# Dense inputs' part of a recommender's first top layer: computed once in the front instead of in each group

### What does this kernel compute?

```python
e = jnp.stack([tbl_f[ids[:, f]] for f in range(39)], axis=1)   # (1024, 39, 16)
Xi = X0 = e
for W, b in ((W0, b0), (W1, b1), (W2, b2)):                    # 128 rows each
    Xi = einsum('hjk,bjd,bkd->bhd', W.reshape(128, 39, -1), X0, Xi) + b[None, :, None]
    res.append(Xi.sum(axis=2))
z = concatenate(res, axis=1)                                   # (1024, 384)
h = concatenate([z, dense_ctx], axis=1)                        # (1024, 400)
h = maximum(h @ W_top1 + b_top1, 0)                            # (1024, 512)
h = maximum(h @ W_top2 + b_top2, 0)                            # (1024, 256)
y = h @ W_top3
```

### What was edited?

The dense inputs of all 1024 samples (16x1024) and their weights (16x512) are loaded in the front into buffers that the main loop uses later. Eight matmuls make the dense part of the first top layer for all samples, ScalarE adds the layer's bias on the way out of PSUM, and eight DMAs store the 2 MB in DRAM. In each group the padded dense product is gone; 256 KB of the stored part are loaded, and VectorE adds them to the other sums. ScalarE then applies the ReLU on SBUF data in one instruction. `top1` moves from step 12 to 11, the ReLU from 13 to 14, `top2` from 15 to 16. The zero padding and its two memsets go.

```diff
+        dense = terms[1][1][0:D, 0:B // H, :].rearrange("p u h -> p (u h)")
+        wt1_dense = terms[1][1][0:D, B // H:B // H + 4, :].rearrange("p u h -> p (u h)")
+        staged = ([terms[0][i][:, u:u + 4, :] for i in range(2) for u in (8, 12, 16)]
+                  + [terms[1][0][:, u:u + 4, :] for u in (0, 4)])
...
+        def dense_bank(k):
+            return (parts[4], ps_x1, ps_misc)[k % 3]
...
+            sp.dma_start(dense, t["dense"]).then_inc(s_densein, 16)
+            sp.dma_start(wt1_dense, t["wt1_dense"]).then_inc(s_densein, 16)
+            sp.dma_start(bt1[:], t["bt1"]).then_inc(s_densein, 16)
...
+            for k in range(8):
+                sp.wait_ge(s_densecopy, k + 1)
+                sp.dma_start(h1_rows[:, k // 2, k % 2 * COLS:(k % 2 + 1) * COLS], staged[k]).then_inc(s_densestored, 16)
...
-                        sp.wait_ge(s_h1, g)
-                    sp.dma_start(dense[0:D, :], t["dense"][:, g * GROUP:(g + 1) * GROUP]).then_inc(s_dense, 16)
+                        sp.wait_ge(s_h1sum, g)
+                    else:
+                        sp.wait_ge(s_densestored, 16 * 8)
+                    sp.dma_start(h1_dense[:], h1_rows[:, :, g * GROUP:(g + 1) * GROUP]).then_inc(s_dense, 16)
...
-                act.wait_ge(s_h1, g + 1)
-                for i in range(4):
-                    act.activation(h1[:, i, :], ps_top[:, i * GROUP:(i + 1) * GROUP], ACT.Relu,
-                                   bias=bt1[:, i:i + 1]).then_inc(s_h1out, 1)
+                act.wait_ge(s_h1sum, g + 1)
+                act.activation(h1[:], h1[:], ACT.Relu).then_inc(s_h1out, 1)
 
             def store_last_h1():
                 for i in range(4):
-                    act.wait_ge(s_h1part, i + 1)
-                    act.activation(h1[:, i, :], last_bank(i)[:, 0:GROUP], ACT.Relu,
-                                   bias=bt1[:, i:i + 1]).then_inc(s_h1out, 1)
+                    act.wait_ge(s_h1sum, GROUPS + i)
+                    act.activation(h1[:, i, :], h1[:, i, :], ACT.Relu).then_inc(s_h1out, 1)
...
+            for k in range(8):
+                act.wait_ge(s_densesum, k + 1)
+                act.activation(staged[k], dense_bank(k)[:].rearrange("p (u h) -> p u h", h=H), ACT.Identity,
+                               bias=bt1[:, k // 2:k // 2 + 1]).then_inc(s_densecopy, 1)
...
+            act.wait_ge(s_densestored, 16 * 8)
...
-                        if blk == 1 and s == 13:
+                        if blk == 1 and s == 14:
...
+            def add_dense(g):
+                dve.wait_ge(s_h1, g + 1)
+                dve.wait_ge(s_dense, 16 * (g + 1))
+                if g:
+                    dve.wait_ge(s_h2, g)
+                dve.tensor_tensor(h1[:], ps_top[:].rearrange("p (i b) -> p i b", i=4), h1_dense[:],
+                                  ALU.add).then_inc(s_h1sum, 1)
...
+            def add_last_dense():
+                dve.wait_ge(s_dense, 16 * GROUPS)
+                for i in range(4):
+                    dve.wait_ge(s_h1part, i + 1)
+                    dve.tensor_tensor(h1[:, i, :], last_bank(i)[:, 0:GROUP], h1_dense[:, i, :],
+                                      ALU.add).then_inc(s_h1sum, 1)
...
-            dve.memset(dense[:], 0.0).then_inc(s_zeroed, 1)
-            dve.memset(wt1_dense[:], 0.0).then_inc(s_zeroed, 1)
...
+                    if g and blk == 1 and s == 12:
+                        add_dense(g - 1)
...
+            add_last_dense()
...
-                    pe.wait_ge(s_dense, 16 * (g + 1))
                 out = ps_top[:, i * GROUP:(i + 1) * GROUP]
                 for k in range(3):
-                    pe.matmul(out, wt1[:, k, i * P:(i + 1) * P], z_top[:, k, :], start=(k == 0), stop=False)
-                ins = pe.matmul(out, wt1_dense[:, i * P:(i + 1) * P], dense[:], start=False, stop=True)
+                    ins = pe.matmul(out, wt1[:, k, i * P:(i + 1) * P], z_top[:, k, :], start=(k == 0), stop=(k == 2))
...
-                    if k == 1:
-                        pe.wait_ge(s_dense, 16 * (g + 1))
-                    else:
-                        pe.wait_ge(s_ztop, 2 * g + (1 if k == 0 else 2))
-                    if k == 3:
+                    pe.wait_ge(s_ztop, 2 * g + (1 if k == 0 else 2))
+                    if k == 0:
+                        pe.wait_ge(s_acc, acc_count(NB - 1, 1, DVE_CHUNKS[-1], len(FIELDS[DVE_CHUNKS[-1]]) - 1, 1))
+                    if k == 2:
                         pe.wait_ge(s_z2out, g + 1)
                     for i in range(4):
-                        if k == 1 and i == 0:
-                            pe.wait_ge(s_acc, acc_count(NB - 1, 1, DVE_CHUNKS[-1], len(FIELDS[DVE_CHUNKS[-1]]) - 1, 1))
-                        rows, weights = ((dense[:], wt1_dense) if k == 1 else
-                                         (z_top[:, (0, None, 1, 2)[k], :], wt1[:, (0, None, 1, 2)[k], :]))
-                        ins = pe.matmul(last_bank(i)[:, 0:GROUP], weights[:, i * P:(i + 1) * P], rows,
-                                        start=(k == 1), stop=(k == 3))
-                        if k == 3:
+                        ins = pe.matmul(last_bank(i)[:, 0:GROUP], wt1[:, k, i * P:(i + 1) * P], z_top[:, k, :],
+                                        start=(k == 0), stop=(k == 2))
+                        if k == 2:
                             ins.then_inc(s_h1part, 1)
 
             def top2_last():
                 for k in range(4):
-                    pe.wait_ge(s_h1out, 4 * (GROUPS - 1) + k + 1)
+                    pe.wait_ge(s_h1out, GROUPS + k)
                     for i, bank in enumerate((ps_top, ps_misc)):
                         ins = pe.matmul(bank[:, 0:GROUP], wt2[:, k, i * P:(i + 1) * P],
...
+            pe.wait_ge(s_densein, 16 * 3)
+            for k in range(8):
+                if k >= 3:
+                    pe.wait_ge(s_densecopy, k - 2)
+                pe.matmul(dense_bank(k)[:], wt1_dense[:, k // 2 * P:(k // 2 + 1) * P],
+                          dense[:, k % 2 * COLS:(k % 2 + 1) * COLS], start=True, stop=True).then_inc(s_densesum, 1)
...
-                        if blk == 1 and s == 12:
+                        if blk == 1 and s == 11:
                             for i in range(4):
                                 top1(g - 1, i)
-                        if blk == 1 and s == 15:
+                        if blk == 1 and s == 16:
                             for i in range(2):
                                 top2(g - 1, i)
...
-            top1_last((1, 0))
+            top1_last((0,))
             z2(g, range(NF))
-            top1_last((2, 3))
+            top1_last((1, 2))
```

More of the change, by code:

```diff
@@ L142, in build @@
         wt1 = sb("wt1", [P, 3, 512])
-        wt1_dense = sb("wt1_dense", [P, 512])
         wt2 = sb("wt2", [P, 4, 256])
@@ L149, in build @@
         ids = sb("ids", [P, GROUPS, NF], I32)
+        h1_rows = nc.dram_tensor("h1_dense_rows", (P, 4, B), F32, kind="Internal").ap()
         x0_rows = nc.dram_tensor("x0_rows", (GROUPS, NF + SHIFTS, GCOLS), F32, kind="Internal").ap()
@@ L173, in build @@
         z_top = sb("z_top", [P, 3, GROUP])
-        dense = sb("dense", [P, GROUP])
+        h1_dense = sb("h1_dense", [P, 4, GROUP])
         h1 = sb("h1", [P, 4, GROUP])
@@ L231, in build @@
         s_z2out = sem("z2_stored")
-        s_dense = sem("dense_loaded")
+        s_dense = sem("h1_dense_loaded")
+        s_densein = sem("dense_operands_loaded")
+        s_densesum = sem("dense_products_done")
+        s_densecopy = sem("dense_products_copied")
+        s_densestored = sem("dense_products_stored")
+        s_h1sum = sem("h1_summed")
         s_h1 = sem("h1_done")
@@ L381, in _ @@
             sp.dma_start(wt3[:], t["wt3"]).then_inc(s_top_w, 16)
-            sp.dma_start(bt1[:], t["bt1"]).then_inc(s_top_w, 16)
             sp.dma_start(bt2[:], t["bt2"]).then_inc(s_top_w, 16)
-            sp.wait_ge(s_zeroed, 2)
-            sp.dma_start(wt1_dense[0:D, :], t["wt1_dense"]).then_inc(s_top_w, 16)
+            for k in range(8):
+                sp.wait_ge(s_densecopy, k + 1)
+                sp.dma_start(h1_rows[:, k // 2, k % 2 * COLS:(k % 2 + 1) * COLS], staged[k]).then_inc(s_densestored, 16)
             for k in range(CHUNKS0):
@@ L806, in _ @@
             for n in range(NB):
+                g, blk = divmod(n, BLOCKS)
                 more = n + 1 < NB
@@ L997, in top2 @@
                 if i == 0:
-                    pe.wait_ge(s_h1out, 4 * (g + 1))
+                    pe.wait_ge(s_h1out, g + 1)
                 for k in range(4):
@@ L1033, in _ @@
                 stay_warm(1)
-            pe.wait_ge(s_top_w, 16 * 7)
-            pe.wait_ge(s_zeroed, 4)
+            pe.wait_ge(s_top_w, 16 * 5)
+            pe.wait_ge(s_zeroed, 2)
             for n in range(NB):
```

### What did one profiled run look like?

How to read it: one execution, slowest core, us unless ns; L and a number is a source line. 1 busy time by engine, 2 the same in 40 slices (tenths; PEclk the granted TensorE clock), 3 DMA queues, 4 the chain that set the end, 5 groups by cost and what they waited for, 6 DMA issues and landing times.

```text
span 1278.9 us, 24088 instructions
## 1 busy us (share of the span) xinstructions
PE 1225.0 (96%) x6899; PEld 1010.7 (79%) x6899; DVE 1019.6 (80%) x2971; ACT 944.4 (74%) x3077; POOL 938.1 (73%) x978
## 2 busy tenths in 40 slices
PE   1679999999999999999999999999999999999998
PEld 0457888888888888788887888888877888888877
DVE  2169999958998699977899589976999778995873
ACT  3157888858887688867888588876888678885883
POOL 6776999958998588967899588985899445552471
PEclk9789999999999999999999999999999999999999
DMA  6256866675666566657555755665666575554350
GB/s 234 45 131 137 165 131 133 131 152 119 133 141 127 122 140 142 141 99 156 121 126 126 152 124 126 139 128 122 139 141 140 98 154 124 131 128 108 73 109 2
DMA packets 126767, 162.77 MB, mean 127 GB/s; under 512 B 74918, under 2 KB 81318, under 8 KB 125423
## 3 DMA queue, kind: packets, MB, share of 16 engines
q0 software_dynamic: 28128, 85.16, 37.3%
q1 hardware_dynamic: 98150, 75.57, 21.5%
q10 hardware_dynamic: 356, 0.50, 0.2%
HBM read 72.39 MB, written 3.87 MB: 60 GB/s over the span
## 4 chain that ended last, share of the span: by engine, by line
PE 90%; POOL 3%; DVE 3%; issue 2%; SPq 1%; ACTq 1%; DMA 1%; ACT 0%; DVEq 0%
PE part L894 23%; PE part L898 22%; PE part L895 22%; PE ps_top L937 5%; PE ps_x L872 4%; PE ps_x L869 3%; PE ps_x L870 3%; POOL gathered L422 3%; PE part L904 2%; DVE terms L765 2%; PE ps_top L949 1%; PE ps_top L1000 1%; PE ps_misc L854 1%; DVE prods_lo L728 1%; ACTq L550 1%
## 5 line engine op out<-in xcount | busy, mean ns | idle before, releaser
L589 ACT ACTIVATE terms<-part,x_t 128x128 f32<-128x128 f32 x2560 | 697.3, 390 | 221.3 <-PE part L898 210.6
L765 DVE SCALAR_TENSOR_TENSOR terms<-part,x_t,terms 128x128 f32<-128x128 f32 x2304 | 634.8, 342 | 151.6 <-PE part L898 149.1
L894 PE MATMUL part<-w_hi,x_hi 128*128 128x512 f32 (+1 forms) x1280 | 511.0, 399 | 5.9 <-DVE terms L765 4.4
L898 PE MATMUL part<-w_hi,x_lo 128*128 128x512 f32 (+1 forms) x1280 | 497.9, 389 | 0.0
L895 PE MATMUL part<-w_lo,x_hi 128*128 128x512 f32 (+1 forms) x1280 | 497.5, 389 | 0.0
L422 POOL DMA_INDIRECT gathered<-in_tbl,ids x312 | 363.8, 1166 | 74.8 <-issue 64.2
L894 PEld LDWEIGHTS part<-w_hi,x_hi 128*128 128x128 f32 x1280 | 241.0, 188 | 69.2 <-DVE terms L765 12.0
L898 PEld LDWEIGHTS part<-w_hi,x_lo 128*128 128x128 f32 x1280 | 240.9, 188 | 52.3 <-DVE x_lo L733 0.3
L895 PEld LDWEIGHTS part<-w_lo,x_hi 128*128 128x128 f32 x1280 | 241.8, 189 | 46.2
L443 POOL TENSOR_TENSOR terms<-terms 128x640 f32<-128x640 f32 x126 | 197.0, 1575 | 83.0 <-DVE prods L719 72.8
L719 DVE TENSOR_TENSOR prods<-x_shifted,x 128x512 f32<-128x512 f32 (+1 forms) x224 | 168.9, 754 | 12.6 <-DMA x_shifted<-x 6.9
(11 more groups left out here) (93 smaller groups left out, 953.7 us busy)
## 6 DMA issues: line engine op xcount, KB each, us to landing
terms<-terms POOLq DMA_DIRECT2D x126, 640.0 KB, 5.9
x_shifted<-x_rows SPq DMA_DIRECT2D x589, 78.0 KB
x<-x_rows SPq DMA_DIRECT2D x21, 312.0 KB
gathered<-in_tbl,ids POOLq DMA_INDIRECT x312, 2.3
x_shifted<-x_rows SPq DMA_DIRECT2D x155, 22.0 KB
x_rows<-gathered SPq DMA_DIRECT2D x77, 40.0 KB
pair_sums<-in_w SPq DMA_DIRECT2D x1, 2496.0 KB, 9.2
w<-in_w SPq DMA_DIRECT2D x1, 2496.0 KB
```

The source lines that it names most:

```text
L589: ins = act.activation(terms[p][q][:, unit(i), :], part[:, k * H:(k + 1) * H], ACT.Copy, scale=x0_t[n % 2][:, 2 * p + q, j:j + 1])
L765: dve.scalar_tensor_tensor(out=total, in0=part_of(n, p, c, q)[:, k * H:(k + 1) * H], scalar=x0_t[n % 2][:, 2 * p + q, j:j + 1], in1=bias1[ ...
L894: pe.matmul(out, hi, w1_hi[:, f, :], start=True, stop=False)
L898: pe.matmul(out, lo, w1_hi[:, f, :], start=False, stop=True).then_inc(s_part, 1)
```

### What were the times without the change?

| what | value |
|---|---|
| time, median of 3 runs | 1281.75 us |
| time of the profiled execution | 1280.66 us |
| its span | 1278.9 us |
| TensorE (PE) busy | 1225.0 us, 96% |
| VectorE (DVE) busy | 1019.6 us, 80% |
| ScalarE (ACT) busy | 944.4 us, 74% |
| GpSimd (POOL) busy | 938.1 us, 73% |
| PE's share of the chain that ended last | 90% |
| PE, VectorE busy from 312 to 340 us | 28.00, 26.88 us |
| PE, VectorE busy from 270 to 279 us | 9.00, 5.86 us |
| dense matmul records inside the groups | 56 of 275 ns, issued from 280.3 to 1177.3 us |
| DMA share from 20 to 30 us, from 40 to 50 us | 0.99, 0.07 |
| mean granted TensorE clock | 0.989 of full speed |

### Did it help?

New time over old: 0.9955, so close to no change.

The kernel after took 1275.01 us (median of 6 runs, 1272.96 to 1277.15) against 1280.81 us before (median of 6 runs): ratio 0.9955, 95% interval 0.9944 to 0.9966. That is 5.8 us less, with an interval of 4.4 to 7.2 us. The profiled run of after took 1277.15 us, the slowest of its six, with a span of 1275.3 us; so its trace holds some 2 us that the median does not.

The account below looks back on a forecast made before the run. The prediction took TensorE, busy without a gap in the steady part, to bound the kernel. Sum: 1281.75 - 6.2 (queue) + 0.2 (front) + 0.3 (last group's handoff) = 1276.0 us, with 8 chances in 10 for 1273.6 to 1279.2.

Parts of the forecast that it names:

- 0.22 us a product, 0.89 us a group, 6.2 us in all: First top layer: dropping four dense passes of 0.22 us shortens TensorE's queue 0.89 us a group, 6.2 us over seven groups.
- VectorE's addition of 0.7 to 0.8 us fits into its idle 3.25 us: First top layer: one 128x512 addition, estimated at 0.7 to 0.8 us, hides in VectorE's 3.25 us idle time.
- ScalarE and the 256 KB loads stay off the path: Each group: ScalarE trades four short activations for one, off the path; the 256 KB load starts a block ahead.
- 0 to 0.5 us for the front, 0.2 in the sum: Front: new matmuls, evictions and stores run during GpSimd's gathers; weight loads move one or two microseconds; cost 0 to 0.5 us.
- "over ten" microseconds of the prediction: Front: weight loads move by one or two microseconds and have over ten to spare.
- 0.3 us for the last group: End: handoff TensorE to VectorE to ScalarE replaces one eviction, adding 0.3 us; removing the dense pass gives little.
- The way to a slower kernel: Front: stores land after the gathers, delaying it some 9 us, 1285 us; slower by over 0.2% had chance 0.04.

### Why was the prediction right?

The main cause of the measured 5.8 us is TensorE's shorter queue in the seven groups. With only four discarded 128x128 products a group put back into the kernel after, it took 1281.31 us, ratio 1.0007 (0.9998 to 1.0016) to before; with the dense product only dropped from the kernel before it took 1273.31 us, ratio 0.9953.

- *The forecast was 0.22 us a product, 0.89 us a group, 6.2 us in all.* It holds. `top1` took 3.49 us of TensorE's queue before and 2.59 us after, 0.90 us less; seven times that is 6.3 us. Between the first group's `z2` and the last block the trace of after is 990.37 - 983.97 = 6.4 us shorter. The Trainium skill says on its page FP8 and Floating Point Precision, section TensorE Precision Notes, that true FP32 takes four passes through the array, and on TensorE: Matmul & The Clock Gate, section "Wait — 56ns, not 53.3ns?", that passes of 128 columns start 55.6 ns apart at 2.4 GHz. The trace agrees: by these figures a product is estimated at 4 x 55.6 ns = 0.22 us, and the rows show 0.22 us. Zero padding cost as much as data: 16 useful rows of 128 had the price of 128. Leaving the padding out would not have helped: the new front products have 16 rows and no padding, and start 1.71 us apart for 512 columns, four times the 0.43 us of a 128-row pass at 1.2 GHz.
- *VectorE's addition of 0.7 to 0.8 us fits into its idle 3.25 us.* It holds: the addition took 0.69 us, and VectorE still waited 1.47 us for TensorE behind it.
- *ScalarE and the 256 KB loads stay off the path.* As far as the trace shows, it holds. TensorE's only waits between 130 and 1250 us in the kernel after are 1.7 us for VectorE's low parts (1.8 before) and 0.8 us for ScalarE's copies (0.8 before). The loads are not among them, nor is the ReLU. That the addition and the loads cost nothing at all was not shown. With the product dropped and nothing added the kernel took 1273.31 us; with the same addition and loads but without the front part it took 1275.8 us. The ratios to before, 0.9953 and 0.9960, differ by less than their intervals, which leave room for a cost of up to some 3 us.
- *0 to 0.5 us for the front, 0.2 in the sum (the early loads, eight matmuls with their evictions, 2 MB of stores).* This term is the least certain one, and it was probably too small. Its argument held only in part. Weights came 1.37 us later (24.91 against 23.54 us) and ScalarE's idle time ahead of the first rows fell from 8.71 to 7.98 us, so there was slack, though not the "over ten" microseconds of the prediction. The stores used most of it: their transfers ended at about 40 us, and ScalarE went on at 42.31 us. By the first product of the main loop little was lost: the three traces with this front have it at 77.38, 76.93 and 76.68 us, the three without at 76.52, 77.00 and 76.86 us, on average 0.2 us earlier. But the front added alone to the kernel before cost 1.5 us (0.4 to 2.7), while the kernel after without its front part (1275.8 us) was not faster than with it (1275.01 us). Where a cost beyond the 0.2 us would arise stays open.
- *0.3 us for the last group, all from the handoff TensorE to VectorE to ScalarE.* Mis-sized: the net was about zero. The longer handoff cost 0.28 us, as forecast. But the removal of the dense pass, which was said to give little as it filled a wait for copies, gave 0.35 us: from the last sums to the `z2` products it was 1263.24 - 1261.36 = 1.88 us before and 1259.29 - 1257.76 = 1.53 us after. A filler is free only as far as it fits into the wait, and this one ran past it: after, TensorE waited 0.37 us for the copies there, before not at all.
- *The way to a slower kernel, stores that land after the gathers and hold the front back by 9 us.* It did not occur, but by some 2 us only: the DMA engines were full of the stores until about 40 us (share 1.07 from 39 to 40 us, 0.16 in the next), and ScalarE's idle time ahead of the first rows ended on the gather, at 42.31 us.

The forecast gain was 5.75 us and 5.8 us was measured. That it came so near is luck in part: the last group was put 0.3 us too high and the front probably too low, and the two errors stand against each other. The mechanism, the shorter queue, does not hang on this.

Of the 2.83 us by which the profiled run of after reached the first group's `z2` later, 0.86 were lost by the start of the main loop, 0.83 more by 95.17 us and 1.13 more by 119.46 us. The last two can be traced, and neither is the front part's own work, which was over by then. The 0.83 us are TensorE's clock. After a wait of some 3.7 us for VectorE it resumed at half clock in both kernels, and stayed there for eight passes of 512 columns before and twelve after (granted clock from 88.5 to 91.5 us: 0.89 before, 0.50 after):

```profile
88.58 0.63 PE L895 MATMUL part<-w_lo,x_hi 128*128 128x512 f32 x1
89.00 0.47 PE L898 MATMUL part<-w_hi,x_lo 128*128 128x512 f32 x1
89.31 0.39 PE L894 MATMUL part<-w_hi,x_hi 128*128 128x512 f32 x1
```

```profile
90.72 0.63 PE L932 MATMUL part<-w_lo,x_hi 128*128 128x512 f32 x1
91.15 0.63 PE L935 MATMUL part<-w_hi,x_lo 128*128 128x512 f32 x1
91.58 0.51 PE L931 MATMUL part<-w_hi,x_hi 128*128 128x512 f32 x1
91.93 0.39 PE L932 MATMUL part<-w_lo,x_hi 128*128 128x512 f32 x1
```

The first fence is TensorE's timeline of the kernel before, the second that of the kernel after. Starts are 0.43 us apart at 1.2 GHz and 0.23 us at 2.4 GHz, so four more slow passes are 4 x 0.20 = 0.8 us. With the front part left out there were fourteen slow passes, and TensorE reached the same transposes at 95.14 us, where the kernel after had 95.17 and the kernel before 93.48. With only the product dropped, in a kernel that is the same as before up to 280 us, the wait was 2.01 us, no pass was slow, and the transposes came at 93.04 us. So this part comes with how the waits fall in a run, and the front's work is not needed for it. The 1.13 us between 95.17 and 119.46 are told in the last section.

### What carries over to other kernels?

Where an engine's queue has no gap, work removed from it counts in full, and work given to another engine in its own pause can cost little or nothing (here no cost was shown, but up to some 3 us of it is not excluded): price the first by the distance between starts in the full stretch (0.22 us a product), and look for the second at the exact step (3.25 us of pause), not in busy shares. A product of 16 rows is paid like one of 128, padded or not, so a small operand that never depends on the loop is a candidate for being multiplied once, ahead of it. What is stored there has to land in time: here 2 us were left. A difference of two microseconds between two traces should be checked against a third kernel before it is called a cost of the change.

### What did the runs show of the hardware?

VectorE and GpSimd held each other up, in single instructions. VectorE's subtraction of 39x512 elements, two inputs from SBUF, takes 0.69 us. In the kernel after one of them took 1.78 us; here it is in VectorE's timeline, and under it GpSimd's timeline of the same time:

```profile
109.67 1.78 DVE L748 TENSOR_TENSOR prods_hi<-prods,prods_hi 39x512 fp32r<-39x512 f32 x1
```

```profile
109.33 1.56 POOL L461 TENSOR_TENSOR terms<-terms 128x640 f32<-128x640 f32 x1 [2.32 <-DMA terms<-terms]
```

GpSimd's addition had started 0.34 us earlier and ended at 110.89; VectorE's instruction ended 0.56 us after that. With the front part left out (again VectorE, then GpSimd) the order was the other way round:

```profile
109.67 0.69 DVE L735 TENSOR_TENSOR prods_hi<-prods,prods_hi 39x512 fp32r<-39x512 f32 x1
```

```profile
109.73 2.06 POOL L453 TENSOR_TENSOR terms<-terms 128x640 f32<-128x640 f32 x1 [2.72 <-DMA terms<-terms]
```

There VectorE was first by 0.06 us and kept its 0.69 us, and GpSimd's addition took 2.06 us in place of 1.56. With one discarded product a piece put back into the kernel after, the collision is the same as in the kernel after (1.73 us). In both, TensorE then waited 0.9 us for this one instruction:

```profile
111.60 0.47 PE L909 MATMUL ps_x<-prods_hi,w_hi 117*128 117x512 f32 x1 [0.89 <-DVE prods_hi L748]
```

This is TensorE's timeline of the kernel after; the wait makes up most of the 1.13 us. The Trainium skill names such a contention on its page GPSIMD Engine Reference, section Key points: GpSimd shares its SBUF interfaces with VectorE and they contend when VectorE's instruction has two SBUF inputs. The rows agree: the one that came second lost 1.09 us where it was VectorE's and 0.50 us where it was GpSimd's. It is not always the second alone that loses. With only the product dropped from the kernel before, VectorE's same instruction met another of GpSimd's (1.49 us in the kernel before), and both became longer by about 0.3 us, VectorE's ending first:

```profile
107.14 0.98 DVE L728 TENSOR_TENSOR prods_hi<-prods,prods_hi 39x512 fp32r<-39x512 f32 x1
```

```profile
106.86 1.83 POOL L479 TENSOR_TENSOR x_blocks<-x_t,own_part 128x320 f32<-128x320 f32 x1
```

Between the kernel after and the one without the front part, VectorE's start was the same, 109.67 us, and what decided was GpSimd's, 109.33 or 109.73 us, each time released by its own transfer. So it seems that a change far from both instructions can bring such a collision on or take it away; no run here changed that alone.
